# Keeping the rows of the residual stream in SBUF over three layers, with the quantised layer's maxima formed one stage earlier

**Profile.** How to read it: one execution, slowest core, us unless ns; L and a number is a source line. 1 busy time by engine, 2 the same in 40 slices (tenths; PEclk the granted TensorE clock), 3 DMA queues, 4 the chain that set the end, 5 groups by cost and what they waited for, 6 DMA issues and landing times. The chain is left out here.

```text
span 2879.5 us, 30722 instructions
## 1 busy us (share of the span) xinstructions
PE 2317.3 (80%) x10172; PEld 1063.0 (37%) x10173; DVE 1430.3 (50%) x3203; ACT 631.2 (22%) x1102; POOL 742.0 (26%) x1108
## 2 busy tenths in 40 slices
PE   8999972886899999738999985348888986599980
PEld 3344331443344444214444442123343433244440
DVE  4987762333531222645566663845655563222226
ACT  2121210111002221113344432223222311002220
POOL 0010002331441112732334332611111111402115
PEclk9999986998899999869999998579999987799995
DMA  6012103224305775646444431230000001402225
GB/s 236 14 38 88 37 0 99 72 80 155 115 8 205 258 253 187 194 150 129 91 97 98 99 77 41 100 144 1 1 16 1 16 16 37 157 26 88 94 80 164
DMA packets 117857, 270.75 MB, mean 94 GB/s; under 512 B 19808, under 2 KB 44000, under 8 KB 110561
## 3 DMA queue, kind: packets, MB, share of 16 engines
q1 hardware_dynamic: 92784, 206.62, 22.8%
q0 software_dynamic: 20336, 54.08, 6.4%
q10 hardware_dynamic: 4608, 8.39, 0.8%
HBM read 200.71 MB, written 63.54 MB: 92 GB/s over the span
## 5 line engine op out<-in xcount | busy, mean ns | idle before, releaser
L1904 DVE CUSTOM_DVE_ANT_0 D_scores<-D_ps,D_mask 128x256 f32<-128x256 f32 (+1 forms) x512 | 174.1, 387 | 79.5 <-PE D_ps L1800 76.1
L1651 POOL TENSOR_SCALAR_AFFINE_SELECT D_probs<-D_probs 128x256 f32<-128x256 f32 x256 | 106.4, 421 | 297.1 <-ACT D_probs L1709 296.8
L1709 ACT ACTIVATE D_probs<-D_ps 128x512 f32<-128x512 f32 (+1 forms) x256 | 125.3, 543 | 158.3 <-PE D_ps L1822 158.3
L2759 DVE TENSOR_REDUCE F_neg_max<-F_ps 128x4 f32<-128x2048 f32 (+1 forms) x64 | 94.0, 1490 | 116.0 <-PE F_ps L2654 107.2
L1181 PE MATMUL C_ps<-C_down_shared,C_hs 128*128 128x512 f32 x256 | 124.4, 636 | 32.1 <-DVE C_acc L1351 15.4
L3158 PE MATMUL G_ps<-G_gate_up,G_xgT 128*128 x304 | 138.0, 597 | 0.0
L1169 PE MATMUL C_ps<-C_xT,C_up_shared 128*128 128x512 f32 x256 | 119.5, 606 | 6.7 <-issue 6.7
L2539 ACT ACTIVATE G_spare<-F_ps 128x1536 f32<-128x1536 f32 (+1 forms) x48 | 76.4, 1591 | 205.7 <-PE F_ps L2670 205.7
L1169 PE MATMUL C_ps<-C_xT,C_gate_shared 128*128 128x512 f32 x256 | 116.3, 595 | 3.4 <-issue 2.8
L297 PE MATMUL A_ps<-A_wo,A_h 128*128 128x512 f32 x160 | 87.2, 697 | 34.8 <-DVE A_h L407 34.8
L1800 PE MATMUL D_ps<-D_k_stack,D_q_stack 96*128 96x256 bf16 (+1 forms) x512 | 92.1, 265 | 9.2 <-DVE D_maxima L1904 7.5
(11 more groups left out here) (425 smaller groups left out, 4686.4 us busy)
## 6 DMA issues: line engine op xcount, KB each, us to landing
C_ring<-moe_experts_dram SPq DMA_DIRECT2D x32, 1536.0 KB, 7.5
qk_parts<-D_parts SPq DMA_DIRECT2D x32, 384.0 KB, 2.5
choice_rows<-G_y SPq DMA_DIRECT2D x38, 256.0 KB, 2.0
A_c<-ctx_dram SPq DMA_DIRECT2D x8, 1024.0 KB, 9.0
slot_rows<-C_y ACTq DMA_DIRECT2D x32, 256.0 KB, 7.4
D_q_stack<-qk_parts SPq DMA_DIRECT2D x16, 384.0 KB, 4.8
D_k_stack<-qk_parts SPq DMA_DIRECT2D x16, 384.0 KB, 7.8
B_res<-B_xg SPq DMA_DIRECT2D x20, 256.0 KB, 2.3
```

What stands on the lines that cost most here:

```text
L1651: last = nc.gpsimd.affine_select(now[:, :, 0:P], now[:, :, 0:P], [[0, 2], [1, P]], ALU.is_ge, 0.0, base=0, channel_multiplier=-1)
L1709: nc.scalar.activation(probs[at % 2][:, 2 * pair:2 * pair + 2, 0:w], ps[:, 4 + unit % 3, :].rearrange("p (h q) -> p h q", h=2)[:, :, 0:w], ...
L1904: last = nc.vector.tensor_tensor_reduce(scores[:, u % 2, h, first:256], ps[:, 2 + u % 2, h * 256 + first:(h + 1) * 256], mask32[:, 0, 0, f ...
L2759: last = nc.vector.tensor_reduce(neg_max[n % 2][:, :, t], ps[:, 0:GROUP, at:at + w], AX_X, ALU.max, negate=True)
```

**Old kernel.**

| what | value |
|---|---|
| median of three runs | 2897.55 us (2891.8 to 2897.57) |
| the profiled execution's own time, and its span | 2881.19 us, 2879.5 us |
| PE, DVE, ACT, POOL busy | 80%, 50%, 22%, 26% of the span |
| stage D, E, F begin with their first transfer at | 1261.21, 1792.71, 1894.65 us |
| E's reductions to the maxima, 128x2048 | 4 of 2.29 us each |
| 1 MB store of rows in D, issue to landing | 6.5 us |
| identity matrix in D, issue to landing | 1.8 us |

**Computes.**

```python
x = _layernorm(x + _L0_ffn_ref(x, ...))     # C: mixture of 64 experts, 4 per row, and shared experts
x = _layernorm(x + _L1_attn_ref(x, Wq, Wk, Wv, Wo))   # D: 32 heads, window of 128 keys behind each query
x = _layernorm(x + _L1_xattn_ref(x, ctx_2048, mask))  # E: product of operands quantised to fp8
x = _layernorm(x + _L1_ffn_ref(x, ...))     # F, G: attention through latents, then routed experts

def _fp8_quant_dequant(x):                  # in E: one scale for the whole array
    amax = jnp.max(jnp.abs(x))
    scale = FP8_E4M3_MAX / jnp.maximum(amax, EPS)
    q = jnp.clip(x * scale, -FP8_E4M3_MAX, FP8_E4M3_MAX).astype(jnp.float8_e4m3fn)
    return q.astype(jnp.float32) / scale
```

**Patch.** The rows live in one SBUF tile `rows` from C to the end, and C, D, E and F work on it in place; the loads and stores of x3, x4 and x5 are gone. D reduces each normalised tile to a column of `amax_row` (16 columns). D's mask is loaded with 256 columns in place of 1024, the two bf16 casts and the wait of TensorE for them are gone, and the masked maxima write their unused full result back over the scores in PSUM. F's constants are allocated around E, and their loads are issued in E.

```diff
-def moe_layer(nc, d, x2, x3):
+def moe_layer(nc, d, x2, acc):
-            for t in range(TILES):
-                sp.wait_ge(normal, t + 1)
-                sp.dma_start(x3[t * P:(t + 1) * P, :], acc[:, t, :]).then_inc(stored_x, 16)
-            sp.wait_ge(stored_x, 16 * TILES)
...
-def window_attention_layer(nc, d, x3, x4):
+def window_attention_layer(nc, d, rows, amax_row):
-        ident, ident16 = sb("ident", [P, P]), sb("ident16", [P, P], BF16)
-        mask32 = sb("mask32", [P, 2, 2, 256])
-        mask16 = sb("mask16", [P, 2, 256], BF16)
+        ident, mask = sb("ident", [P, P]), sb("mask", [P, 256])
-        x = [sb(f"x{j}", [P, 4, D]) for j in range(3)]
+        x = [rows[:, 4 * b:4 * b + 4, :] for b in range(B)]
...
             sp.dma_start(ident[:], d["ident"]).then_inc(ident_in, 16)
-            load_x(0)
             for w, n, arrived in ((wq, "Wq", wq_in), (wk, "Wk", wk_in)):
                 sp.dma_start(w[:], d["win_" + n].rearrange("(k p) n -> p k n", p=P)).then_inc(arrived, 16)
-            sp.dma_start(mask32[:], d["window_mask"]).then_inc(mask_in, 16)
+            sp.dma_start(mask[:], d["window_mask"][:, 0, 0, :]).then_inc(mask_in, 16)
             for w, n, arrived in ((wv, "Wv", wv_in), (wo, "Wo", wo_in)):
                 sp.dma_start(w[:], d["win_" + n].rearrange("(k p) n -> p k n", p=P)).then_inc(arrived, 16)
-            load_x(1)
-            load_x(2)
...
-                if i == 6:
-                    sp.wait_ge(stored, 16)
-                    load_x(3)
-                if i >= 4 and i % 4 == 1:
-                    store(i // 4 - 1)
-            sp.wait_ge(stored, 16 * B)
...
             pe.wait_ge(ident_in, 16)
-            pe.wait_ge(presets, 1)
...
+                    now = ps[:, 2 + u % 2, h * 256 + first:(h + 1) * 256]
                     last = nc.vector.tensor_tensor_reduce(
-                        scores[:, u % 2, h, first:256], ps[:, 2 + u % 2, h * 256 + first:(h + 1) * 256], mask32[:, 0, 0, first:256],
+                        now, now, mask[:, first:256],
                         1.0, -3e38, ALU.add, ALU.max, maxima[n % 2][:, head, t:t + 1])
...
                 nc.vector.tensor_scalar(row, row, mv[:, t, 0:1], rstd[:, t:t + 1], ALU.subtract, ALU.mult).then_inc(y_ready, 1)
-
-            dve.wait_ge(ident_in, 16)
+                dve.wait_ge(y_ready, n + 1)
+                nc.vector.tensor_reduce(amax_row[:, n:n + 1], row, AX_X, ALU.max, apply_absolute_value=True)
+
             dve.wait_ge(mask_in, 16)
-            nc.vector.tensor_copy(ident16[:], ident[:])
-            nc.vector.tensor_copy(mask16[:].rearrange("p h q -> p (h q)"),
-                                  mask32[:, 1].rearrange("p h q -> p (h q)")).then_inc(presets, 1)
...
-def fp8_layer(nc, d, x4, x5, c_scale, c_quant):
+def fp8_layer(nc, d, x, amax_row, c_scale, c_quant, load_constants):
...
-            for b in range(B):
-                sp.dma_start(x[:, b * 4:b * 4 + 4, :], x4[b * S:(b + 1) * S, :].rearrange("(t p) n -> p t n", p=P)
-                             ).then_inc(x_in[b], 16)
...
-            for t in range(0, TILES, 2):
-                sp.wait_ge(y_ready, t + 2)
-                sp.dma_start(x5[t * P:(t + 2) * P, :].rearrange("(t p) n -> p t n", p=P), x[:, t:t + 2, :]).then_inc(stored, 16)
-            sp.wait_ge(stored, 16 * TILES // 2)
+            load_constants(sp)
...
-            for b in range(B):
-                dve.wait_ge(x_in[b], 16)
-                last = nc.vector.tensor_reduce(amax_row[:, b:b + 1], rows(b), AX_X, ALU.max, apply_absolute_value=True)
-            steps.after(last)
             nc.vector.tensor_reduce(amax[:], amax_row[:], AX_X, ALU.max).then_inc(amax_ready, 1)
...
-def latent_layer(nc, d, x5, out):
+def latent_layer(nc, d, acc, amax_row, c_scale, c_quant, out):
...
+            def load_constants(sp):
+                sp.dma_start(ident[:], d["ident"]).then_inc(ident_in, 16)
+                sp.dma_start(ln1[:], d["lat_ln1"]).then_inc(ln1_in, 16)
...
+            fp8_layer(nc, d, acc, amax_row, c_scale, c_quant, load_constants)
...
         def mean_squares(b):
-            dve.wait_ge(x_in[b], 16)
```

More of the change, by code:

```diff
@@ L919, in moe_layer @@
         ps = ctx.enter_context(nc.psum_tensor("C_ps", [P, 8, 512], F32))
-        acc, xT = sb("acc", [P, TILES, D]), sb("xT", [P, KD, TOKENS])
+        xT = sb("xT", [P, KD, TOKENS])
         w_shared = [sb(n, [P, KD, SHARED * F_SHARED]) for n in ("gate_shared", "up_shared")]
@@ L960, in moe_layer @@
             sem(n) for n in ("gate_s", "up_s", "th_s_ready", "gu_ready", "hs_ready", "down_s", "added"))
-        rows_in, summed, var_ready, rstd_ready, shift_ready, normal, stored_x = (
-            sems("gathered_rows", AHEAD), sem("summed"), sem("var_ready"), sem("rstd_ready"), sem("shift_ready"), sem("normal"),
-            sem("stored_x"))
+        rows_in, summed, var_ready, rstd_ready, shift_ready, normal = (
+            sems("gathered_rows", AHEAD), sem("summed"), sem("var_ready"), sem("rstd_ready"), sem("shift_ready"), sem("normal"))
         dve_step, pool_step = sem("dve_step"), sem("pool_step")
@@ L1542, in window_attention_layer @@
         v = [sb(f"v{j}", [P, 4, HEADS, 2 * DK]) for j in (0, 1)]
-        scores, maxima = sb("scores", [P, 2, 2, 256]), [sb(f"maxima{j}", [P, HC, 4]) for j in (0, 1)]
+        maxima = [sb(f"maxima{j}", [P, HC, 4]) for j in (0, 1)]
         m_hi, m_mid, m_lo, m_rest = (sb(n, [HC * 4, P], t) for n, t in (("m_hi", BF16), ("m_mid", BF16), ("m_lo", BF16), ("m_rest", F32)))
@@ L1553, in window_attention_layer @@
         ident_in, mask_in, wq_in, wk_in, wv_in, wo_in = (sem(n) for n in ("ident_in", "mask_in", "wq_in", "wk_in", "wv_in", "wo_in"))
-        x_in, stored = [sem(f"x_in{b}") for b in range(B)], sem("stored")
         parted, stacked, m_stacked = [sem(f"parted{j}") for j in (0, 1)], [sem(f"stacked{c}") for c in range(4)], sem("m_stacked")
-        presets, ones_ready, v_cleared = sem("presets"), sem("ones_ready"), sem("v_cleared")
+        ones_ready, v_cleared = sem("ones_ready"), sem("v_cleared")
         x_turned, xT_ready, qk_ready, hi_ready, rest_ready, mid_ready, lo_ready = (
@@ L1572, in _ @@
         def _(sp):
[L1573 to L1578, removed]
             def write_parts(m):
@@ L1756, in fill @@
                 if kind == "turn_x":
-                    pe.wait_ge(x_in[b], 16)
                     for c in range(KD):
-                        last = nc.tensor.transpose(ps[:, bank, c * P:(c + 1) * P], x[b % 3][:, t, c * P:(c + 1) * P], ident[:])
+                        last = nc.tensor.transpose(ps[:, bank, c * P:(c + 1) * P], x[b][:, t, c * P:(c + 1) * P], ident[:])
                     last.then_inc(x_turned, 1)
@@ L1937, in add @@
                 dve.wait_ge(out_ready, n + 1)
-                row = x[b % 3][:, t, :]
+                row = x[b][:, t, :]
                 nc.vector.tensor_tensor(row, ps[:, number["out", n] % 2, :], row, ALU.add).then_inc(summed, 1)
@@ L2004, in fp8_layer @@
         ident, ident16 = sb("ident", [P, P]), sb("ident16", [P, P], BF16)
-        x, mask = sb("x", [P, TILES, D]), sb("mask", [P, B, D])
+        mask = sb("mask", [P, B, D])
         wq, xq = sb("wq", [P, B, KD, D], BF16), [sb(f"xq{j}", [P, 4, D], BF16) for j in (0, 1)]
@@ L2008, in fp8_layer @@
         xqT = [sb(f"xqT{j}", [P, KD, S], BF16) for j in (0, 1)]
-        amax_row, amax, amax_all = sb("amax_row", [P, B]), sb("amax", [P, 1]), sb("amax_all", [P, 1])
+        amax, amax_all = sb("amax", [P, 1]), sb("amax_all", [P, 1])
         scale, inverse, power = sb("scale", [P, 1]), sb("inverse", [P, 1]), sb("power", [P, 1])
@@ L2013, in fp8_layer @@
         ps = ctx.enter_context(nc.psum_tensor("E_ps", [P, 4, 512], F32))
-        ident_in, mask_in, w_in, stored = (sem(n) for n in ("ident_in", "mask_in", "w_in", "stored"))
-        x_in = [sem(f"x_in{b}") for b in range(B)]
+        ident_in, mask_in, w_in = (sem(n) for n in ("ident_in", "mask_in", "w_in"))
         amax_ready, all_ready, scale_ready, inverse_ready, ident_ready = (
@@ L2207, in sb @@
             return ctx.enter_context(nc.sbuf_tensor("G_" + name, shape, dt))
-        acc, hT = sb("acc", [P, TILES, D]), sb("hT", [P, KD, TOKENS])
+        hT = sb("hT", [P, KD, TOKENS])
         at_all, share_all = sb("at_all", [P, TILES, TOP_K]), sb("share_all", [P, TILES, TOP_K])
@@ L2215, in latent_layer, with const, sem @@
         normed = nc.dram_tensor("normed", (TOKENS, D), F32).ap()
-        with ExitStack() as inner:
-            latent_attention(nc, d, x5, inner, acc, hT, at_all, share_all, ident, ln2, spare, shared, normed)
+        with ExitStack() as constants:
+            def const(name, shape, dt=F32):
+                return constants.enter_context(nc.sbuf_tensor("F_" + name, shape, dt))
+            def sem(name):
+                return stage_semaphore(nc, constants, "F_" + name)
+            turn, mask32, rope, half_rows = const("turn", [P, P]), const("mask32", [P, P]), const("rope", [P, 2, S]), const("half_rows", [P, 2])
```

(62 more changed lines are left out.)

**Effect.** The edit saved 1.5% of the run time.

| | before | changed |
|---|---|---|
| median | 2895.2 us (4 runs, 2891.8 to 2897.57) | 2851.2 us (4 runs, 2843.58 to 2858.66) |
| profiled execution | 2881.19 us, span 2879.5 us | 2848.47 us, span 2846.1 us |

The ratio is 0.9849, with a 95% interval of 0.9818 to 0.9879: the change takes 44 us off, 35 to 53 by the interval. The two profiled executions differ by 33.4 us of span, as the one of before was a quick one.

The account below looks back on a forecast made before the run. The prediction saw waits at three stage boundaries, where nothing overlaps, and TensorE nearly always running in D. Gains of 8.5 + 19 + 20 + 10 = 57.5 us, less 3 paid, took 2897.5 to 2843 us, range 2828 to 2860.

Parts of the forecast that it names:

- D's start: Start of D: without the wait for the mask's cast, the first projection comes at about 7 us, not 26.4; 19 us gained.
- The crossing from C to D: Between C's last normalisation and D's first transfer: without stores to land, about 2 us should be left; 8.5 us gained.
- D to E: From D's last store to E's first scaling: 26.3 us, of which some 6 us are left; 20 us gained.
- E to F: From E's last normalisation to F's first DVE instruction: 12.1 us, of which a crossing of 2 is left; 10 us gained.
- What is paid: Inside D: 9 us more DVE work for sixteen reductions, charged at 3 us; the maxima's PSUM write taken as free.
- The sixteen reductions: In D: sixteen 128x512 reductions, 9 us of DVE work, charged 3 us, 0.6 of it at D's end.
- The maxima's result in PSUM: In D: masked maxima writing PSUM in place of SBUF taken as free within 5 us, hidden mostly by DVE's idle time.

**Why the prediction was right on the whole, and where it was wrong.**

The prediction gave 2843 us, 2828 to 2860, as 57.5 us gained less 3 us paid; 2851.2 us was measured, 44 us below the kernel before. The direction held and so did most of the gain. The sum was some 10 us too good by the medians, and 19 by the traces, where the stretches it was made of gave 35.2 us and not 54.5: one term was not there at all and two were mis-sized. That the time fell inside the range is in part luck, since 35.2 us below the kernel before would be 2860, the range's edge; the other 9 us come from outside these stretches.

**The main cause.** From C's end to F's first projection 35.2 us went, in three places: 17.5 us at the start of the attention stage D, 14.3 us between D's end and E's first scaling, 10.3 us between E's end and F's first instruction, less 6.7 us that D lost inside. The first is mostly not the rows: with the mask's load and casts alone taken out of the kernel before, and every row still going through DRAM, it took 2876.09 us against 2893.84, and the first masked maximum came 35.3 us into D instead of 49.0 (31.5 with the whole change). The other two are the rows: no store to wait for at the end, no load to wait for at the start.

**D's start, forecast at 19 us: right.** The forecast put the first projection about 7 us into D, 26.4 before; it came at 6.3. It was argued that TensorE waited for a cast behind loads and a GpSimd memset. The trace of before shows how:

```profile
1268.95 13.75 POOL L1638 MEMSET D_k_stack<- 3x16384 bf16 x1
1274.61 8.17 DVE L1953 CAST D_ident<-D_ident 128x128 bf16<-128x128 f32 x1 [24.73 <-DMA D_mask<-window_mask_dram]
...
1809.44 0.22 DVE L2140 CAST E_ident<-E_ident 128x128 bf16<-128x128 f32 x1
```

DVE first waited 13.4 us for the mask's load. Then the cast of the 128x128 identity took 8.17 us, until the 13.75 us memset of D's key stack ended, where the same cast in E took 0.22 us. With mask and casts alone taken out, TensorE's first transposes waited for the rows' load and came 6.2 us into D and not 21.9: 7.2 of these 15.7 us are the mask's later landing, 8.5 the casts. The Trainium skill, GPSIMD Engine Reference, section Specifications, says that GpSimd shares its SBUF interfaces with VectorE and contends with it in a 2-port mode; the trace agrees, as the cast that met the memset took 8.17 us. Of the 20 us, 17.5 reached the first maximum; 2.5 went because the first projection ran slower, 6.12 us for 3.67. Windows of the changed kernel (stretch, busy us and counts of PE, PEld, DVE, ACT, POOL, granted clock, DMA share, GB/s):

```profile
1255.00:1266.20 11.20, 0.00 (x0) 0.00 (x0) 0.00 (x0) 0.72 (x1) 0.00 (x0) 0.50 0.00 1
1268.00:1272.50 4.50, 3.76 (x16) 3.00 (x16) 0.00 (x0) 2.35 (x4) 4.44 (x3) 0.50 0.91 316
1272.50:1278.50 6.00, 5.93 (x8) 2.57 (x9) 0.00 (x0) 0.00 (x0) 5.87 (x4) 0.58 1.03 384
```

and of the kernel before, the first projection:

```profile
1287.50:1291.00 3.50, 3.43 (x8) 1.63 (x9) 0.00 (x0) 0.00 (x0) 0.00 (x0) 1.00 0.00 0
```

TensorE had idled through the crossing and was granted 0.50 (1.2 GHz); in the changed kernel the clock was still at 0.58 in the first projection, in the kernel before it was back at 1.00 (2.4 GHz). Of the six traces in which D starts without the mask's casts, five have this projection at 5.7 to 6.1 us and one, that with F's constants loaded late, at 3.67 us and 1.00, so this term is not fixed by the change.

**The crossing from C to D, forecast at 8.5 us: wrong, it is 0.** The step that failed is "D's first transfer is issued only after the last stores have landed", taken as its cause. It was issued after them, but not because of them. The stores had landed at 1252.8; GpSimd's drain at the end of C's program went on until 1257.6, 8.5 us long, and 47 semaphore clears took 3.1 us more. All of this is the same in the changed kernel: 10.5 us before and after. With the sixteen stores put back into the changed kernel the crossing is 10.5 us again, and the time 2854.39 us.

**D to E, forecast at 20 us: right in kind, 14.3 measured.** Some 6 us were to be left of 26.3; 12.1 were. The crossing itself, taken as 2 us, takes 3.6 us, nearly all of it 47 semaphore clears. The 2 us came from D's end in the trace of before with 6.5 us for the store's landing, the median of D's stores; the last one landed after 4.3 us, and the crossing behind it was 4.0 us there. And 6 us leave room for little more than the partition maximum's own 0.38 us, while GpSimd needs 7.4 us to get ready for it. The instruction that configures GpSimd for it, in the kernel before and in the changed one:

```profile
L2049 POOLq MODIFY_POOL_CONFIG  x2: 10/10/10, 1793.0 to 1793.0; - x2
```

```profile
L2015 POOLq MODIFY_POOL_CONFIG  x2: 10/10/10, 1782.4 to 1782.5; - x2
```

In the kernel before it came 16.8 us ahead of the maximum, at 1809.76, while DVE waited for rows and reduced them, and the maximum then started as soon as its operand was there; in the changed kernel the operand was ready at 1782.36 and the maximum started at 1789.64. With the rows in SBUF this became the wait that ends last. The Trainium skill, GPSIMD Engine Reference, section Instruction dispatch, says that the first call to a freshly loaded GpSimd kernel pays a load of about 6 us which no instruction in the profile shows; the trace agrees, with 7.4 us labelled "issue", and the wait comes back: with one more partition maximum 31 us earlier, in D, that one waited 5.9 us, the one in E still 7.3, and the time was 2860.96 us. The preparation also ate what forming the maxima in D was to bring: with the four reductions back in E the first scaling came 1.8 us later, D was 4.4 us shorter, and the time was 2850.04 us.

**E to F, forecast at 10 us: right.** It was 10.3 us, in part by luck: the crossing of 2 us, read from D's end, was too short there, and fits here (1.8 us) because E has only 22 semaphores to clear and not D's 47. The early loads of F's constants had no part in it: with them issued in F again the first projection started 10.8 us into F, as with them issued in E.

**What is paid, forecast at 3 us: 6.7 measured.** This is the second mis-sized term. The sixteen reductions were charged 3 us; with them taken out of D again it was 4.4 us shorter. They delay the maxima on their way to TensorE: its waits for the transfer of the stacked maxima are 12.3 us in 11 waits with the reductions and 9.1 us in 5 without. The maxima's result in PSUM was put at nothing, "free within 5 us". Done alone in the kernel before, it made the 128x256 maximum 454 ns for 421 and the read of its accumulator 142 for 83, 20 us of DVE work; D got 7.6 us longer and the time was 2898.44 us against 2893.84. Of these 7.6 us, 3.5 are the same matmuls at a granted clock of 0.96 for 0.97, which is not shown to be the write's doing, and TensorE's waits rose by 4.1 us. In the changed kernel without the reductions, which has the write and no loads or stores of rows, D from its first maximum to its last inverse deviation took 474.8 us, 1.8 more than in the kernel before. So the write costs a few us and not nothing, and whether more than 5 is not settled. DVE's idle time was the wrong measure: the forecast had DVE 70% busy, it is 305.8 of D's 531.5 us, 58%, and even with that much idle time part of the work came through, as TensorE hands two banks back and forth with it.

**Outside these stretches.** The medians fell by 44 us, the stretches by 35.2. The interval reaches down to 35 us, so the other 9 are not assigned to anything. At least in part they go with which executions were drawn: 19 more runs of the kernel before took from 2880.8 us, at a mean granted clock of 0.898, to 2900.55 at 0.891, and its traced execution, 2881.19 us, had 0.899. The four variants of the changed kernel gained 33.3 to 38.7 us in the stretches and 34.2 to 43.8 in their medians.

**What to carry to other kernels.**

Where stages meet, list every engine's last and first event, drains and semaphore clears too, before a wait is put down to the transfer that ended near it: a wait is worth only what lies between it and the next one under it. Data kept in SBUF saves both the store's landing and the load's, but uncovers what had been hidden beside them, here GpSimd's 7.4 us of preparation. A small cast that meets a long GpSimd memset can hold TensorE for as long as the megabytes ahead of it (here 8.5 us against 7.2), and it is found by reading which instruction released TensorE, not by adding up bytes.

**What the runs showed of the hardware that was not expected.**

- GpSimd's drain at a stage's end took 8.5 us in C and 4.6 us in B, which both have indirect transfers of GpSimd's, but 1.1 us in A and 0.65 us in D and E, which have none. In C the last of them had been issued 25 us before the drain began; that they are the cause was not tried.
- The partition maximum costs GpSimd 5.9 to 7.4 us of preparation, and the ordinary instruction behind it another 7.0 us; a use 31 us earlier did not help the next, with ordinary GpSimd instructions in between.
- A DVE result in PSUM in place of SBUF made a 128x256 maximum 33 ns longer, and the read of the accumulator behind it 59 ns.
- A DVE cast that met a GpSimd memset was not slowed in proportion but held until the memset ended: 8.17 us in place of 0.22, and in the kernel with the PSUM write alone, where it began a little earlier before the memset's end, 8.65 us.
